# Which store the sync engine pairs with a load in a depthwise convolution

**Profiler page.** One profiled execution on the slowest core, in us unless ns is written; L12 is line 12 of the kernel. 1 busy time (PEld: TensorE's weight loads), 2 busy tenths in 40 slices (PEclk: granted clock), 3 DMA queues, 4 the chain that ended last, 5 costly groups with the idle time before them and its releaser, 6 DMA issues.

```text
span 792.7 us, 9037 instructions
## 1 busy us (share of the span) xinstructions
PE 620.3 (78%) x3584; PEld 336.1 (42%) x3584; DVE 747.0 (94%) x523; ACT 704.2 (89%) x538; POOL 0.2 (0%) x4
## 2 busy tenths in 40 slices
PE   3786788788788787788797787798787687787786
PEld 1343444444444444444444344354444344344343
DVE  8899999999999999999999999999999899899992
ACT  3896999999999989989989889989999899899885
POOL 0000000000000000000000000000000000000000
PEclk9998999999999999999999999999999999999999
DMA  9799999999999999999999999999999999999976
GB/s 367 293 373 400 364 380 407 418 423 420 422 423 423 422 422 424 424 424 421 423 424 424 422 423 423 425 419 422 421 426 415 414 420 415 416 413 422 415 303 257
DMA packets 37157, 320.96 MB, mean 405 GB/s; under 512 B 4204, under 2 KB 4348, under 8 KB 4348
## 3 DMA queue, kind: packets, MB, share of 16 engines
q1 hardware_dynamic: 36948, 320.34, 98.1%
q10 hardware_dynamic: 168, 0.06, 0.0%
HBM read 160.34 MB, written 160.04 MB: 404 GB/s over the span
## 4 chain that ended last, share of the span: by engine, by line
DMA 40%; DVE 26%; ACT 21%; issue 9%; PE 3%; ACTq 0%
DMA out_rows<-ob 40%; DVE xb L237 12%; ACT lo L142 10%; DVE hi L230 6%; ACT ob L150 6%; DVE xb L219 4%; PE sums L289 3%; ACT bands L157 2%; ACT xb L134 2%; DVE lo L244 2%; PE band_ps L273 1%; DMA ones<-ones_rows 1%; DVE wd L211 0%; ACTq L163 0%; DVE wa L203 0%
## 5 line engine op out<-in xcount | busy, mean ns | idle before, releaser
L289 PE MATMUL sums<-hi,bands 128*128 128x407 f16 x1536 | 524.9, 342 | 152.2 <-ACT ob L150 89.5
L289 PE MATMUL sums<-lo,bands 128*128 128x407 f16 x1536 | 524.1, 341 | 0.0
L150 ACT ACTIVATE ob<-sums 128x1221 f32<-128x1221 f32 x256 | 305.6, 1195 | 61.1 <-DMA out_rows<-ob 43.4
L237 DVE SCALAR_TENSOR_TENSOR xb<-hi,xb 128x2444 f32<-128x2444 f16 x128 | 345.3, 2698 | 0.0
L142 ACT ACTIVATE lo<-xb 128x2444 f16<-128x2444 f32 x128 | 287.3, 2246 | 9.7 <-DVE xb L237 9.6
L289 PEld LDWEIGHTS sums<-hi,bands 128*128 128x128 f16 x1536 | 151.5, 99 | 311.3 <-ACT ob L150 127.6
L230 DVE TENSOR_SCALAR hi<-xb 128x2444 f16<-128x2444 f32 x128 | 182.7, 1428 | 24.2 <-ACT xb L134 24.1
L289 PEld LDWEIGHTS sums<-lo,bands 128*128 128x128 f16 x1536 | 151.4, 99 | 103.0 <-issue 6.4
L219 DVE TENSOR_SCALAR xb<-xb 128x2444 f32<-128x2444 f32 x103 | 146.9, 1427 | 0.4 <-DMA xb<-x_rows 0.4
L157 ACT ACTIVATE bands<-band_ps 128x768 f16<-128x768 f32 x128 | 105.2, 822 | 11.1 <-PE band_ps L273 11.1
L244 DVE TENSOR_SCALAR lo<-lo 128x2444 f16<-128x2444 f16 x128 | 101.3, 792 | 4.7 <-ACT lo L142 4.7
(11 more groups left out here) (8 smaller groups left out, 2.7 us busy)
## 6 DMA issues: line engine op xcount, KB each, us to landing
xb<-x_rows SPq DMA_DIRECT2D x128, 1222.0 KB, 20.7
out_rows<-ob SPq DMA_DIRECT2D x128, 1221.0 KB, 18.4
w<-w_rows SPq DMA_DIRECT2D x1, 108.0 KB
ones<-ones_rows ACTq DMA_DIRECT2D x1, 54.0 KB
spread<-spread_rows ACTq DMA_DIRECT2D x1, 2.2 KB
```

The source lines that it names most:

```text
L150: nc.scalar.activation(ob[:, t % OB, :].rearrange("p (c n) -> p c n", c=CH)[:, :, h * HALF:(h + 1) * HALF], sums[:, h, :, 0:HALF], ACT.Cop ...
L237: nc.vector.scalar_tensor_tensor(x, hi[:, t % HB, :], -TO_HALF_GRID, x, ALU.add, ALU.subtract).then_inc(rest_ready, 1)
L289: last = nc.tensor.matmul(sums[:, h, c, 0:HALF], band, parts[k][:, first:first + HALF], start=(side == 0 and k == 0), stop=(side == 1 and ...
```

**Old kernel.**

- time, median of 3 runs: 790.36 us (790.19 to 790.39)
- the profiled execution: its own time, its span: 794.51 us, 792.7 us
- VectorE (DVE) busy: 747.0 us, 94%
- ScalarE (ACT) busy: 704.2 us, 89%
- TensorE (PE) busy: 620.3 us, 78%
- tile queue (q1): 320.34 MB, 98.1% of 16 engines' span
- chain that ended last: DMA 40%, DVE 26%, ACT 21%, issue 9%, PE 3%
- load, issue to landing: 20.7 us (median)
- store, issue to landing: 18.4 us (median)

**Task.**

```python
xq = round_to_fixed(x)            # clip(floor(x / 2**-16) * 2**-16, -2**15, 2**15 - 1)
wq = round_power_of_2(weight)     # sign * exp2(clip(round(log2(|w|)), -14, 0))
out = conv_general_dilated(xq, wq, window_strides=(1, 1), padding=((1, 1), (1, 1)),
                           feature_group_count=C)
```

**Modification.**

`BEHIND = 2` takes the place of `MOVE = 1`. Before, the order was load 8, store 0, load 9, store 1, load 10 and so on: the load behind the conversion of tile t, then the store of tile t. After, it is load 8, load 9, load 10, store 0, load 11, store 1: the load behind the conversion of tile t, then the store of tile t-2. When the loads have run out the stores follow alone.

```diff
-MOVE = 1
+BEHIND = 2
...
-            for first in range(0, TILES, MOVE):
-                for t in range(first, first + MOVE):
-                    if t + XB < TILES:
-
-                        sp.wait_ge(lo_made, t + 1)
-                        load(t + XB)
-                for t in range(first, first + MOVE):
-                    store(t)
+            for step in range(TILES + BEHIND):
+                t = step + XB
+                if t < TILES:
+
+                    sp.wait_ge(lo_made, t - XB + 1)
+                    load(t)
+                if step >= BEHIND:
+                    store(step - BEHIND)
```

More of the change, by code:

```diff
@@ L32 @@
 XB, HB, LB, OB = 8, 4, 4, 4
-MOVE = 1
+BEHIND = 2
 EVERY, AT = 5, 4
-assert TILES % MOVE == 0 and MOVE < XB and MOVE < OB and JOIN * GROUP <= 512 // (PRODUCTS // 2)
+assert JOIN * GROUP <= 512 // (PRODUCTS // 2)
 GRID = 2.0 ** -16
```

**Outcome.** Run time stayed within half a per cent, up by 0.3%.

After the change the kernel takes 792.76 us against 790.48 us before: a ratio of 1.003 with a 95% interval of 1.0022 to 1.0037, that is 1.7 to 2.9 us slower, 2.3 us at the medians. The forecast was 791.8 us.

A forecast was written before the change was run, and what follows sets the result against it. Two close limits: full DMA queue, 5.9 us a tile, and VectorE, 5.8 us. Stores delayed 5.9 us less 4 us of hole filled was given as about +1.5 us, at 792 us; predicted 791.8 us, range 788 to 796.5.

The forecast's parts named there:

- Every store from the third on has two more loads ahead of it, 5.9 us.: In the DMA queue: an early load passes two stores, putting 2 x 2.95 = 5.9 us more traffic ahead of each store.
- About 4 us of the hole to fill.: At 20 to 40 us, about 5.2 us of the queue are empty; early loads were to fill about 4 us.
- later the queue is full: After the start: early loads find no empty queue time and only push stores back; no separate size given.
- The sum, "5.9 - 4 = about +1.5 us, at 792 us": Whole run: queue-order cost of 5.9 us less 4 us of hole filled, given as about +1.5 us, at 792 us.
- At the end one more tile has to be computed and stored after the last load, without traffic beside it.: End of the run: one more tile's compute and store follow the last load with no traffic beside them; no separate size.
- the first term: In the DMA queue: two more loads ahead of every store from the third on, 5.9 us of traffic.
- The early loads themselves buy nothing.: VectorE's loads: VectorE hardly ever waits for a load, so loads issued about one tile earlier gain nothing themselves.
- The way to the other side: Hole fills whole, stores held less as VectorE sets the first 200 us: up to 3 us shorter, 787.5 us; faster 0.25.
- A slower pairing per tile: Experiments' rival: new load-store pairing slows each tile a little; +0.4 us for 24 tiles, +1.9 us for 104; no chance given.

**Why the prediction was right, and which of its terms was mis-sized.**

**The main cause.** The changed order puts two more loads of 1222 KB ahead of every store in a queue that is full, and ScalarE can't evict a tile until the store of four tiles earlier has landed. At 423 GB/s a load takes about 2.95 us, so each store lands up to 5.9 us later relative to the work and the pipeline slips once, by about that. For the queue, which moves the same bytes in either order, the same time shows at the end: the loads run out two tiles earlier, so that from the landing of the last load to that of the last store 41.6 us pass instead of 30.3, and the queue is empty for 17.1 us of the 90 us from 700 us on instead of 11.7. These are two views of one cost, not two costs. Against it, the early loads use time at the start in which the queue stood empty. Both halves were measured alone: with the new order only from tile 24 on the kernel was 5.4 us slower (ratio 1.0068, interval 1.0049 to 1.0088); with it only for the first 24 tiles it was 3.4 us faster (0.9957, 0.9936 to 0.9977). Their sum is +2.0 us, and the whole change measured +2.3 us (1.003, 1.0022 to 1.0037).

**"Every store from the third on has two more loads ahead of it, 5.9 us."** Right in mechanism and nearly in size (by the issue order it is so from the first store on, until the loads have run out). With the order switched only for the last 28 of 128 tiles the kernel was 4.9 us slower (3.2 to 6.7), two stores just behind the switch took 23.5 us to land instead of 17.7, and one eviction waited 5.44 us for its store. On this the Trainium skill, page DMA: Bandwidth & Descriptors, section Queues, rings and completion order, says that each DMA engine consumes the descriptors of a ring in order, though a later one may finish its write first. The trace agrees with the first half, by these 5.8 us; the second it doesn't show.

**"About 4 us of the hole to fill."** This is the term that was mis-sized, together with "later the queue is full". The hole, the stretch from 20 to 40 us in which the queue stood partly empty, filled more fully than foreseen: the DMA share there went from 0.74 to 0.98, 4.8 us. (The load that had stood behind the first store could go at 24.85 us, not at the estimated 27 to 28 us.) But a second one opened, which the sum did not have: from 60 to 80 us the share fell from 1.00 to 0.93, and to 0.99 in the 20 us on either side. There the sync engine issued nothing from 63.4 to 71.6 us, much as before, and the load that used to leave at 63.1 us had left at 59.8 us. From 20 to 100 us the queue is empty for 0.4 + 0.2 + 1.4 + 0.2 = 2.2 us where it was 5.2 us, so the net filling is 3.0 us and the sum 5.9 - 3.0 = +2.9 us. With the 6.0 us of a second trace of the kernel before, on another chip, it is 5.9 - 3.8 = +2.1 us. The measured +2.3 us lies between these.

**The sum, "5.9 - 4 = about +1.5 us, at 792 us".** 5.9 - 4 is 1.9, which with the 790.36 us before gives 792.3 us; the forecast of 791.8 us is lower by that slip. 792.76 us was measured. Part of the closeness is luck: the cost was put at 5.9 us and measured alone at 5.4 and 4.9 us, the filling was put at 4 us and came to 3.0 to 3.8 us, and the two errors partly cancel.

**"At the end one more tile has to be computed and stored after the last load, without traffic beside it."** Right in kind and too small: it was two tiles. After the last load had landed the stores took another 41.6 us instead of 30.3, which is 11.3 us or two tiles of VectorE's 5.8 us. The queue was empty for 5.4 us more in the last 90 us, the same 5.9 us that the first term counts, so it must not be added to them. It is not where the tiles fall behind: after a switch at tile 24 the low parts are 5.1 us late at tile 48 and 4.8 us at tile 127. The expectation written ahead of the runs, that the whole loss would be found in the last 50 us, holds for the queue's empty time and not for the tiles.

**"The early loads themselves buy nothing."** Right as meant: VectorE waited 0.3 us for loads after the change and 0.4 us before. There is a bound on the other side. With each load held back by one store from tile 24 on, a gain of 2.95 us was expected and 1.4 us (0.1 to 2.7) measured. VectorE then waited 15.1 us for loads; whether that took the other half was not isolated.

**The way to the other side, "the hole fills whole and the stores are held less".** The first half of it was near the truth, and it still could not win: measured alone, filling the hole is worth 3.4 us and the order costs 5.4 us. It wins only where the two are parted, with the loads early in the first 24 tiles and not later.

**A slower pairing per tile** was the rival. It falls: 28 tiles in the new order cost 4.9 us and 104 tiles 5.4 us, and the middle of the run is at 423 GB/s and 1.01 in either order.

**TensorE's clock** doesn't explain the steps. The kernel before had mean granted clocks of 0.965 to 0.977 of full speed, the one with the new order from tile 24 on 0.967 to 0.976, the one with it in the first 24 tiles 0.965 to 0.981. Among the 21 runs of the kernel before, those with a lower clock tended to be slower, by 0.24 us for each 0.001 (which causes which is not shown). By that slope the mean clocks would account for an estimated 0.5 of the 5.4 us, 0.8 of the 3.4 us and 1.4 of the 4.9 us. With the loads held back the mean clock was 0.020 higher, which by that slope would be 4.8 us, and the kernel was 1.4 us faster; so the slope is not shown to be what the clock is worth. With the new order for the last 28 tiles, where the tiles fall behind by 4.7 us from one to the next, the cause is seen directly as a wait of 5.44 us for a store.

**What to carry to other kernels.**

In a kernel like this one, whose loads and stores share a full queue, their order is a position and not a rate: two loads moved ahead of the stores cost about their transfer time once (4.9 to 5.4 us of 5.9), however many tiles follow, and this is repaid only by the empty time that they fill. The tiles fall behind where stores begin to hold the work; the queue is empty for it at the end, when the loads have run out early. So count the loads ahead of a store, in time, and find where the queue is empty; run the loads ahead there and stay just ahead of the consumer once the queue is full. A steady stretch that looks the same in both traces doesn't clear such a change: compare when a given tile is reached, in traces of the same chip, and how long the stores run on after the last load.

**What the runs showed of the hardware.**

- Read and write traffic together held 421 to 423 GB/s from 300 to 500 us of all seven traces, whichever of a load and a store was issued first.
- The landing time of a store hardly moved in the steady state between kernels 2.3 us apart (medians of 18.4 and 18.0 us in the two traces before, 18.3 us after). The ring of four output buffers, which holds back the next eviction, is the likely reason: a longer queue then appears as a delay of the work and not as a longer latency. That was not tested. Only in the tiles just after a switch of order could the extra 5.8 us be read from it.
- With the loads held back, TensorE's mean granted clock stood at 0.990 to 0.995 instead of 0.965 to 0.977. TensorE's waits had moved, from the evictions (84.9 us before, 42.7 us then) to VectorE's high parts (28.8 and 75.9 us). Why the clock is granted more fully then was not looked into; the kernel was 1.4 us faster in all.
